# A three-layer sequence kernel: the MLP of the first half of the batch runs after both halves' cross-attention, with one set of weight loads

### What is the reference?

```python
def _forward(x, xf_1, xf_2, ...):
    h = _layer_norm(x, ln1_scale, ln1_offset)
    x = x + _cross_attention(h, xf_1, wq1, bq1, wk1, bk1, wv1, bv1, wo1, bo1, bias_k1, bias_v1)
    h = _layer_norm(x, ln2_scale, ln2_offset)
    x = x + _cross_attention(h, xf_2, wq2, bq2, wk2, bk2, wv2, bv2, wo2, bo2, bias_k2, bias_v2)
    h = _layer_norm(x, ln_mlp_scale, ln_mlp_offset)
    h = jax.nn.gelu(h @ w_fc1 + b_fc1, approximate=False) @ w_fc2 + b_fc2
    return x + h
```

### What was edited?

The two halves' groups form one run of 16: the first group of hf 1 follows the last of hf 0 as any group follows another, with its value and key tiles made beside hf 0's last heads. Both MLPs stand at the end. Each MLP weight block is loaded and split once and used by both halves, so 8 weight blocks fewer are loaded and split. hf 1's context is split over hf 0's during hf 0's last group, piece by piece behind the last key tile of each sequence, through a staging tile of its own (`ctx_raw`). Two normalisations are taken inside groups, and their result is kept in spare places (`kept`) until the split rows (`h_pair`) are free: hf 1's first one in hf 0's last group but one, and that of hf 0's MLP in hf 1's first group. hf 0's first MLP block fills the place behind the last group's heads. hf 1's MLP input and hf 0's hidden units lie where the context was. The MLP's products are made column by column (`linear`) instead of input by input.

```diff
         if i + 1 < len(groups):
...
+BLOCK.update({("M", hf, *tag[2:]): n for tag, n in BLOCK.items() if tag[0] == "M" for hf in range(NH)})
...
+KEPT_NORMS = {(0, 1, NG - 1): ("X", 1, 0), (1, 0, 1): ("M", 0)}
+KEPT_UNTIL = {(0, 1, NG - 1): ("X", 1, 0), (1, 1, NG - 1): ("M", 0)}
...
+    def mlp_block(hf, g, name, beside=()):
+        tag, beside = ("M", hf, g, name), list(beside)
+        use(tag)
+        for co in range(CT):
+            do("linear", tag, co)
+            if beside:
+                do(*beside.pop(0))
+        if hf == NH - 1:
             done(tag)
+    def mlp_first():
+        tag = ("M", 0, 0, "in")
+        use(tag)
+        for co in range(CT):
+            do("linear", tag, co)
+            next_item()
+        next_item()
+    def mlp_rest():
+        mlp_block(0, 0, "out", late_norm(("M", 1))[:3])
+        mlp_block(0, 1, "in", late_norm(("M", 1))[3:])
+        for hf, g, name in ((1, 0, "in"), (1, 0, "out"), (1, 1, "in"), (0, 1, "out"), (1, 1, "out")):
+            mlp_block(hf, g, name)
+        for g in range(2, NG):
+            for name in ("in", "out"):
+                for hf in range(NH):
+                    mlp_block(hf, g, name)
...
-        items(keys(group, 1, 2))
+        context = [("ctx_next", hf + 1, n) for n in range(HB * CT)] if after and after[0] != hf else []
+        if context:
+            do("ctx_next", hf + 1, -1)
+        items(keys(group, 1, 2), [("split_rows", KEPT_UNTIL[group], ct) for ct in range(CT)] if group in KEPT_UNTIL else [])
         if after:
             do("load_rows", i + 1)
-        items(values(group, 2))
+        beside = items(values(group, 2), context[:-CT])
...
-        if after and after[0] == hf:
-            items(values(after, 0))
+        if after:
+            beside = items(values(after, 0), context[-CT:])
             first = keys(after, 0, None)
+            if after[0] == hf and after[1] != att:
                 items(first[:2])
                 linear(("X", *group, "o"))
                 norm = items(first[2:], late_norm(("X", hf, 1)))
                 items(values(after, 1), norm)
+            elif after in KEPT_NORMS:
+                items(first[:2])
+                norm = items(first[2:], late_norm(KEPT_NORMS[after]))
+                linear(("X", *group, "o"))
+                items(values(after, 1), norm)
+            else:
+                items(first, beside)
+                linear(("X", *group, "o"))
+                items(values(after, 1))
         else:
-            items([()] * 5)
+            mlp_first()
             linear(("X", *group, "o"))
-            for piece in late_norm(("M", hf)):
-                do(*piece)
-            mlp(hf)
-            if after:
-                norm = items(values(after, 0), late_norm(("X", hf + 1, 0)))
-                norm = items(keys(after, 0, None), norm)
-                items(values(after, 1), norm)
+            mlp_rest()
...
+            over = sb(late, "over", [P, HN])
+            ctx_raw = sb(late, "ctx_raw", [P, 2, SP])
...
+        kept = [under_sx[:, 0:HN], under_w[:, 0:HN], under_late_v[:, 0:HN], over[:, :]]
+        h_last = (columns(ctx_pair[0], 0), columns(ctx_pair[0], 1))
+        hidden_pairs = ((columns(ctx_pair[1], 0), columns(ctx_pair[1], 1)), q_pair)
...
             def ctx_ready(hf, bb):
-                key = ("ctx", bb) if hf == 0 else ("next", HB * CT - 1)
+                key = ("ctx", bb) if hf == 0 else ("next", bb * CT + CT - 1)
                 q.wait_ge(*LO.at(*key))
...
-                q.wait_ge(*PROD.at(("X", hf - 1, 1, NG - 1, "o"), CT - 1))
-                e.activation(ctx_pair[0][:, bb, ct, :], row_raw[:, n % 2, 0:SP], ACT.Copy).then_inc(*HI.mark("next", n))
+                q.wait_ge(*TILE.at((hf - 1, 1, NG - 1), "k", bb, HG - 1))
+                e.activation(ctx_pair[0][:, bb, ct, :], ctx_raw[:, n % 2, :], ACT.Copy).then_inc(*HI.mark("next", n))
```

More of the change, by code:

```diff
@@ L141, in weight_order @@
     for i, (hf, att, g) in enumerate(groups):
-        if att == 0 and g == 0:
+        if i == 0:
             sv, sk, third = [spare[(2 * NG + k) % NW] for k in range(NW)]
@@ L146, in weight_order @@
             enter(unit_x(att, "q", g), third, ("X", hf, att, g, "q"))
[L147 to L150, removed]
+        if i + 1 < len(groups):
+            _, att1, g1 = after = groups[i + 1]
+            enter(unit_x(att1, "v", g1), third, ("X", *after, "v"))
+            enter(unit_x(att1, "k", g1), sv, ("X", *after, "k"))
             enter(unit_x(att, "o", g), sk, ("X", hf, att, g, "o"))
-            enter(unit_x(att1, "q", g1), sk, ("X", hf, att1, g1, "q"))
+            enter(unit_x(att1, "q", g1), sk, ("X", *after, "q"))
             sv, sk, third = third, sv, sk
@@ L567, in late_norm @@
         return [("norm_a", tag), ("norm_m", tag), ("norm_b", tag), ("norm_c", tag)]
[L569 to L580, removed]
-            done(tag)
[L582 to L588, removed]
+    def mlp_block(hf, g, name, beside=()):
[6 more added lines that the diff above has]
+        if hf == NH - 1:
+            done(tag)
+    def mlp_first():
[14 more added lines that the diff above has]
+                    mlp_block(hf, g, name)
     fetch(1)
@@ L621, in make_plan @@
         for bb in range(2, HB):
-            items(keys(group, bb, 2))
+            beside = items(keys(group, bb, 2), beside)
             if bb + 1 < HB:
-                items(values(group, bb + 1))
-        if after and after[0] == hf:
-            items(values(after, 0))
+                beside = items(values(group, bb + 1), beside)
+        if after:
+            beside = items(values(after, 0), context[-CT:])
             first = keys(after, 0, None)
[L628 to L632, removed]
+            if after[0] == hf and after[1] != att:
                 items(first[:2])
@@ L659 @@
 NORMS = [piece[1] for piece in PLAN if piece[0] in ("norm_b", "r_std")]
+MLP_IN = [piece[1] for piece in PLAN if piece[0] == "linear" and piece[1][0] == "M" and piece[1][3] == "in" and piece[2] == 0]
+SQUARES_BEFORE = {piece[1]: [p[1] for p in PLAN[:n] if p[0] == "norm_b"] for n, piece in enumerate(PLAN) if piece[0] == "load_rows"}
 def build(nc, xT, ctxT, ctx_tok, s0, shift, weights_in, mix1, mix2, dec1, dec2, cols, rows, consts, out):
@@ L777, in build @@
             ctx_pair = (sb(late, "ctx_hi", [P, HB, CT, SP], F32R), sb(late, "ctx_lo", [P, HB, CT, SP], F32R))
-            sb(late, "under_sx", [P, 528])
+            under_sx = sb(late, "under_sx", [P, 528])
             w_hi = [sb(late, f"w_hi{i}", [P, CT, D], F32R) for i in range(NW)]
@@ L784, in build @@
             k_pair = (sb(late, "k_hi", [P, HG, SP], F32R), sb(late, "k_lo", [P, HG, SP], F32R))
-            sb(late, "under_w", [P, 576])
+            under_w = sb(late, "under_w", [P, 576])
             h_pair = (sb(late, "h_hi", [P, CT, HN], F32R), sb(late, "h_lo", [P, CT, HN], F32R))
             pt_both = [sb(late, f"pt{i}", [P, 3, 2, L], F32R) for i in range(2)]
-            sb(late, "under_late_v", [P, 448])
+            under_late_v = sb(late, "under_late_v", [P, 448])
             row_pair = sb(late, "row_pair", [1, 2, D], F32R)
@@ L825, in build, with columns, h_of @@
         sq3 = [row_raw[:, i, 0:HN] for i in range(2)]
+        kept = [under_sx[:, 0:HN], under_w[:, 0:HN], under_late_v[:, 0:HN], over[:, :]]
+        def columns(tile, n):
+            return tile[:, :, :, :].rearrange("p b c t -> p (b c t)")[:, n * T:(n + 1) * T].rearrange("p (c t) -> p c t", c=CT)
+        h_last = (columns(ctx_pair[0], 0), columns(ctx_pair[0], 1))
+        hidden_pairs = ((columns(ctx_pair[1], 0), columns(ctx_pair[1], 1)), q_pair)
+        def h_of(tag):
+            return h_last if tag == ("M", NH - 1) else h_pair
         def mixed(name, hf):
@@ L840, in norm_place @@
                         [tmp_b[:, ct, :] for ct in range(CT)])
-            return ([x[:, ct, tag[1], :] for ct in range(CT)], [cen3[:, ct, :] for ct in range(CT)], [sq3[ct % 2] for ct in range(CT)])
+            cen = kept if tag in KEPT_NORMS.values() else [cen3[:, ct, :] for ct in range(CT)]
+            return ([x[:, ct, tag[1], :] for ct in range(CT)], cen, [sq3[ct % 2] for ct in range(CT)])
         def norm_stat(tag, bank):
@@ L905, in pair_of @@
         def pair_of(tag):
-            return h_pair if tag[-1] in ("q", "in") else q_pair
+            if tag[0] == "M":
+                return h_of(tag[:2]) if tag[-1] == "in" else hidden_pairs[tag[1]]
+            return h_pair if tag[-1] == "q" else q_pair
         def banks_of(tag):
@@ L914, in banks_of @@
                 return [0, 1, 2, 7] if name == "q" and tag[3] == 0 else [0, 1, 2]
-            return [0, 1, 2, 3] if name == "in" else [4, 5, 6, 7]
+            return [0, 1, 2] if name == "in" else [5, 6, 7]
         def mix_names(layer):
@@ L1330, in taken @@
                 elif name == "q":
-                    if tag[3] or tag[2]:
+                    if GROUPS.index(tag[1:4]):
```

(57 more changed lines are left out.)

### Where does the old version spend its time?

The page is one execution under the profiler, slowest core; times in us unless marked ns, Lnnn a source line. Parts: engine busy times, 40 slices in busy tenths (PEclk is TensorE's granted clock), DMA queues, the critical chain, the costliest instruction groups (busy, mean ns, idle before and its releaser), DMA issues.

```text
span 3197.8 us, 37048 instructions
## 1 busy us (share of the span) xinstructions
PE 2939.4 (92%) x14360; PEld 2256.8 (71%) x14360; DVE 1755.1 (55%) x3424; ACT 1219.2 (38%) x2717; POOL 771.6 (24%) x372
## 2 busy tenths in 40 slices
PE   8988998999987999999899998888999999999979
PEld 4533443443443888888788887778888878888868
DVE  1148868497883446546446446445446455546444
ACT  1132332322232345434445344445345444445343
POOL 0026546266652011121111120121111111111101
PEclk9988898998998999999999998899999999999979
DMA  4310110020121011011011011220111010111011
GB/s 187 150 65 27 36 55 27 28 78 14 53 79 53 14 40 40 27 40 40 27 40 40 27 40 40 89 80 27 40 40 33 35 40 27 40 40 40 27 40 65
DMA packets 29629, 154.63 MB, mean 48 GB/s; under 512 B 5312, under 2 KB 10432, under 8 KB 13968
## 3 DMA queue, kind: packets, MB, share of 16 engines
q1 hardware_dynamic: 29456, 152.27, 13.6%
HBM read 150.29 MB, written 1.84 MB: 48 GB/s over the span
## 4 chain that ended last, share of the span: by engine, by line
PE 74%; DVE 13%; ACT 8%; issue 3%; DMA 2%; POOL 1%; SPq 0%; ACTq 0%; DVEq 0%; POOLq 0%
PE ps L1011 13%; PE ps L1105 13%; PE ps L1218 5%; PE ps L1220 5%; PE ps L1219 5%; PE ps L1237 4%; PE ps L1235 4%; PE ps L1236 4%; PE ps L1272 3%; PE ps L1024 3%; ACT w_hi L1314 3%; DVE scratch L1878 2%; PE ps L1259 2%; PE ps L1145 2%; PE ps L1185 2%
## 5 line engine op out<-in xcount | busy, mean ns | idle before, releaser
L922 POOL TENSOR_TENSOR w_lo<-raw,w_hi 128x2048 fp32r<-128x2048 f32 (+1 forms) x80 | 332.2, 4153 | 1826.8 <-ACT w_hi L1314 1826.8
L1235 PE MATMUL ps<-ctx_hi,w_hi 128*128 128x376 f32 x1024 | 349.8, 342 | 3.3 <-DVE q_lo L1650 2.6
L1236 PE MATMUL ps<-ctx_lo,w_hi 128*128 128x376 f32 x1024 | 345.6, 338 | 0.0
L1237 PE MATMUL ps<-ctx_hi,w_lo 128*128 128x376 f32 x1024 | 345.3, 337 | 0.0
L1218 PE MATMUL ps<-w_hi,ctx_hi 128*128 128x512 f32 (+1 forms) x768 | 308.5, 402 | 9.3 <-DVE ctx_lo L922 5.5
L1945 POOL TENSOR_TENSOR buf<-buf,r 128x896 f32<-128x896 f32 x128 | 270.5, 2115 | 179.5 <-DVE buf L1793 152.3
L1219 PE MATMUL ps<-w_lo,ctx_hi 128*128 128x512 f32 (+1 forms) x768 | 304.5, 396 | 0.0
L1220 PE MATMUL ps<-w_hi,ctx_lo 128*128 128x512 f32 (+1 forms) x768 | 303.7, 395 | 0.0
L1590 ACT ACTIVATE scratch<-ps,soft 112x376 f32<-112x376 f32 x256 | 147.3, 575 | 405.7 <-DVE soft L1874 405.7
L1272 PE MATMUL ps<-pt,v_hi 128*128 128x224 f32 (+1 forms) x768 | 222.1, 323 | 63.6 <-DVE pt L922 63.6
L1793 DVE TENSOR_TENSOR_SCAN buf<-w,ps 128x448 f32<-128x448 f32 x256 | 268.9, 1073 | 9.3 <-PE ps L1185 4.0
(11 more groups left out here) (233 smaller groups left out, 6165.5 us busy)
## 6 DMA issues: line engine op xcount, KB each, us to landing
raw<-weights SPq DMA_DIRECT2D x80, 1024.0 KB, 4.8
plain<-weights SPq DMA_DIRECT2D x40, 1024.0 KB, 4.8
row_raw<-ctxT SPq DMA_DIRECT2D x16, 188.0 KB, 2.4
r<-ctxT SPq DMA_DIRECT2D x3, 752.0 KB, 8.0
k<-ctxT SPq DMA_DIRECT2D x3, 752.0 KB, 10.7
w<-ctxT SPq DMA_DIRECT2D x3, 752.0 KB, 13.0
v<-ctxT SPq DMA_DIRECT2D x3, 752.0 KB, 15.7
x<-xT SPq DMA_DIRECT2D x2, 896.0 KB, 13.8
```

Of the source, the lines that this page charges most:

```text
L922: return e.tensor_tensor(dst, src, hi.bitcast(F32), ALU.subtract)
L1235: e.matmul(ps[:, bank, 0:SP], hi, ctx_pair[0][:, bb, ct, :], start=ct == 0, stop=False)
L1236: e.matmul(ps[:, bank, 0:SP], hi, ctx_pair[1][:, bb, ct, :], start=False, stop=False)
L1237: m = e.matmul(ps[:, bank, 0:SP], lo, ctx_pair[0][:, bb, ct, :], start=False, stop=ct == CT - 1)
```

### How fast was the old version?

| | |
|---|---|
| median of 3 runs | 3198.83 us (3195.99 to 3200.23) |
| profiled execution | 3199.71 us, span 3197.8 us |
| TensorE matmul (PE) busy | 2939.4 us, 92% of the span |
| VectorE (DVE) busy | 1755.1 us, 55% |
| ScalarE (ACT) busy | 1219.2 us, 38% |
| GpSimd (POOL) busy | 771.6 us, 24% |
| chain of waits, by engine | PE 74%, DVE 13%, ACT 8%, issue 3%, DMA 2% |
| granted TensorE clock, mean | 0.953 |

### What happened to the run time?

The edit saved 1.5% of the run time.

The changed kernel takes 3151.48 us (median of four runs, 3145.03 to 3153.94) against 3199.53 us before: 48 us less, ratio 0.9848, interval 0.9831 to 0.9865.

The account below looks back on a forecast made before the run. TensorE was taken to set the time, idling and losing clock at two seams; gains of 49 and 24 us, together 73 us, less 11 us charged, give 62 us, or 3137 us, range 3120 to 3158 us.

Parts of the forecast that it names:

- the likeliest case: Whole kernel: 3137 us, a gain of 62 us, with faster at chance 0.94.
- the sum: Between the halves' attention: 897 matmuls, 75 us for 384 and 96 us for 513, 171 instead of 220 us, gain 49 us.
- The charge for the context split: Among tile evictions: 11 us estimated for context split pieces, their load waits and two kept normalisations, taken off 73 us.
- The way to the other side: ScalarE and VectorE: context pieces and two normalisations hold up evictions, 75 us lost, time 3201 us; slower has chance 0.03.
- the term that was mis-sized: Kernel end: 516 matmuls in 75 and 25 us, 100 instead of 127.8 us; 4 us left for store and tail, gain 24 us.
- The rate: MLP: runs densely at 51 matmuls per 10 us, so its 8 blocks of 48 need 75 us.
- The weight loads that fall away: MLP: 8 weight loads fewer, mostly beside TensorE already, counted for nothing.

### Why was the prediction right on direction and range, and what it mis-sized?

The prediction was 3137 us, between 3120 and 3158 us; 3151.48 us was measured, 48 us less than before where 62 us less was forecast. Direction and range held, and the likeliest case was 14 us too low.

In what follows the first seam is the place between the two halves' attention, the last seam is the end of the kernel from its last group on, and a fill is the independent work put behind the last heads of a half. What a variant loses is told by its ratio to the kernel before on the same chip, which is good to some 7 us, and in brackets by the medians as they are.

The main cause of the measured gain is the one that was forecast: TensorE, which sets the time, got independent products beside chains that had stood alone at the two seams. With nothing put behind the last heads of the first half the kernel took 3166.4 us, 19 us more than the changed one (15); with nothing put behind the last heads of the second half it took 3162.3 us, 14 us more (11); with both undone it took 3176.3 us, 28 us more (25), and only 20.6 us of gain were left. So the two fills are worth 25 to 28 us of the 48. By the traces they add: the first seam is 135.3 us long with its fill undone and with both undone, and the last seam 291.8 and 291.9 us, in place of 121.4 and 276.5 us.

The other 20 us or so are the move itself: the MLP and two normalisations no longer stand between the halves. The trace of the kernel with both fills undone shows where they lie. Its first seam is 36 us shorter than before, the MLP's own 78 us taken out. 15 us of that are the normalisation before the MLP, in which TensorE was busy for 7.0 us at a clock of 0.67; 11 us are the MLP, which took 89 us beside the context split where its blocks need 78 us; 10 us are the second half's first tiles, which took 37 us beside its first normalisation and take 26 us without it. Against this stand 8 us in the two groups that now take the normalisations, and 6 us in the last seam. These parts are read from the two traces; no run put one of them back alone.

**The first seam: the sum met, in part by luck.** The prediction took 49 us there, and charged 11 us for the context split and two normalisations put among the tile evictions. From the last query product of the first half to the first of the second the time went from 249.5 to 121.4 us; less 78 us for the MLP that left it, 50 us, the context split already paid in it. The two groups that took a normalisation each got 5.3 and 2.8 us longer. That leaves 42 us net where 38 us were forecast. But the prediction counted the second half's first query product among the chains that would be covered, and it was not: behind it TensorE still waits 6.3 us for the first softmax, as before, and is idle for 6.7 of 24 us at a clock of 0.86. Other parts of the seam gave that much more than was counted.

**The charge for the context split: small, as counted.** With the second half's context neither loaded nor split this stretch is 3.4 us shorter and the kernel's time is the same within its interval (3148.9 us, ratio 0.9848 as with it). Of the 11 us charged, 3.4 + 5.3 + 2.8 = 11.5 us are found. The way to the other side that the prediction named, 75 us of held-up evictions, did not come: of the 16 pieces, each with some 0.5 us on ScalarE and 0.75 us on VectorE, little reached TensorE, and ScalarE waited for their loads for 0.8 us in all, where beside the MLP of the kernel before it had waited 20.9 us.

**The last seam: the term that was mis-sized, 10 us where 24 us were forecast.** The prediction counted every stretch as dense TensorE work once something stood beside it: of the 18.6 us of the last 127.8 us in which TensorE was idle before, it left 4 us for the store and the tail. But from the last query product to the end TensorE was idle for 25.7 us before and is idle for 24.5 us after. Three things show why; they overlap with the small waits of an ordinary group, which its rate already held, and with the 4 us that it had set aside, and so do not add up to 14 us exactly.

- The rate. It took 51 matmuls per 10 us from single rows, in which a matmul on the edge counts on both sides, and so 75 us for 8 blocks. Between block starts the trace has 9.73 us for 48, or 78 us for 8: some 3 us of the 14.
- The fill hides only part of the last heads' chain. Four products of the MLP stand between the heads, and TensorE is still idle for 10.6 of 40 us. The longest waits in the changed kernel from there to the second half's first MLP products (engine, line, what it waited for: us, times, longest):

```profile
PE ps L1305 <- DVE pt L955: 7.0, 4, 2.8
PE ps L1044 <- DVE q_lo L955: 3.0, 1, 3.0
PE ps L1044 <- DVE ctx_lo L955: 2.4, 1, 2.4
```

  The product of a head with its values waits for the split of its probabilities (`pt`), and the output product for the split of the last heads (`q_lo`); `ctx_lo` are hidden units of the first half, whose split ended last before the second half's first MLP product. In an ordinary group 7 tiles stand between the heads, here 4 products.
- The joint MLP has waits of its own, some 6 us of them in its last 127 us:

```profile
PE ps L1044 <- DVE x L1697: 2.4, 3, 0.8
PE ps L1044 <- DVE q_lo L955: 2.2, 1, 2.2
PE ps L1044 <- ACT over L1377: 1.5, 2, 0.7
```

  `q_lo` is the second half's first slice, whose output product follows its input product with nothing between; `x` and `over` are products that wait for a bank of theirs to be read out. Four blocks take 40.9 us, of which 1.5 us are such waits.

What the last seam did gain is nearly all clock: with idle time down by only 1 us, some 9 of the 10 us lie in the time that the products themselves take. Before, the granted clock fell to 0.50 around the last heads and again at the normalisation (0.74, 0.79 and 0.70 over the heads, the output product and the normalisation), after TensorE had stood idle there; after, it is 1.00 from the heads to the first MLP products. The Trainium skill (TensorE: Matmul & The Clock Gate, "What's actually happening") puts it as "the default state is throttled, and activity releases the throttle". The trace agrees: with the fill of the last seam taken out TensorE is idle for 12.4 of 37 us among the heads in place of 10.6 of 40 us, and the clock is back at 0.75 there and at 0.80 in the output product.

**The weight loads that fall away: counted as nothing, and worth 9 to 13 us.** With own weights for each half the kernel took 3160.1 us, 13 us more than with shared ones (9). The step of the prediction that failed is that loads beside TensorE are free: they are, in the flow (the last 8 blocks take 85.2 us with 8 loads or with 4), but not where the work of another chain stands behind them in an engine's order. There ScalarE waited 7.3 us for a load to land before it could split it, VectorE's share of the split waited with it, the centring and the square of the last normalisation stood behind that, and TensorE waited 8.0 us for the square. This is a cost that the new order would have without sharing, not a gain against the kernel before.

**The rest of the distance.** The profiled execution gained 54.7 us, 7 us short of the forecast; the median is 6 us slower than it, at a mean clock of 0.963 against 0.965 in the other runs. Their records show no more than that. In the variant without the first half's fill, whose last seam has the same order of work, that seam took 280.7 us in place of 276.5 us, with four stretches of 3.4 us at half clock in place of one; so the same order can run slower there, but whether the slower executions did stays open.

The Trainium skill (Perfetto Trace Analysis, "Optimization Strategy") says that performance may be improved by interleaving where a kernel has regimes with different most-contended engines. The trace agrees in part: of the stretches of the two seams only the 15 us of each normalisation before the MLP had another engine busier than TensorE (VectorE 8.8 and 8.7 us, TensorE 7.0); among the first half's last heads TensorE was the busiest engine even while it waited (27.1 of 39 us), and interleaving gave time there too.

### What carries over to other kernels?

A seam between two stages is worth what its idle time and its clock take together, and independent work of the next stage placed into it gives most of that back, provided there is enough of it: seven tiles hid the last heads' chain nearly wholly, four products hid it only in part. Taking a chain out of the seam and into a group, where tiles stand beside it, was worth much here too: the normalisation before the MLP held 15 us in the seam, and the two that were moved cost 8 us together. Size a fill by the chain that it must cover, step by step, and not by the work that it holds. A load that is hidden in the flow can still cost time where an engine that handles it has a critical chain's step queued behind it.

### What did the runs show of the hardware that was not expected?

Nearly equal idle time went with very different clock. From the last query product to the end TensorE was idle for 25.7 of 208.3 us before and for 24.5 of 276.5 us after, in waits of up to 4.8 us before and up to 3.0 us after, and the records have half clock for 37.6 us of it before (20.5, 13.7 and 3.4 us) and for 3.4 us after. The same wait of 2.8 us among the last heads was followed by 3.4 us at half clock before and by none after. So the idle time alone does not give the clock here. Whether the length of the waits or the work between them made the difference no run separates.
